# Masking the exponentials of the transposed scores on DVE instead of the scores on PE

**Trace summary.** How to read it: one execution, slowest core, us unless ns; L and a number is a source line. 1 busy time by engine, 2 the same in 40 slices (tenths; PEclk the granted TensorE clock), 3 DMA queues, 4 the chain that set the end, 5 groups by cost and what they waited for, 6 DMA issues and landing times.

```text
span 527.6 us, 8970 instructions
## 1 busy us (share of the span) xinstructions
PE 469.1 (89%) x3210; PEld 346.9 (66%) x3210; DVE 392.3 (74%) x1020; ACT 223.2 (42%) x476; POOL 278.9 (53%) x195
## 2 busy tenths in 40 slices
PE   1983879999998999898998999898999988899976
PEld 1983748676685876667585877667586864457754
DVE  4799895668777676879875676878865688785782
ACT  2730463645635426352524427343533335254540
POOL 5086091827554655393926464492927358230372
PEclk9996798999999999999998999999999999799988
DMA  9407313431464040312473040313342040602002
GB/s 254 156 2 199 81 40 71 131 81 44 96 208 96 6 104 13 78 44 65 117 228 73 18 100 5 91 31 81 116 138 71 5 99 18 161 22 102 1 0 80
DMA packets 31900, 43.88 MB, mean 83 GB/s; under 512 B 7408, under 2 KB 12400, under 8 KB 31856
## 3 DMA queue, kind: packets, MB, share of 16 engines
q1 hardware_dynamic: 27008, 37.68, 26.9%
q10 hardware_dynamic: 4848, 5.64, 3.6%
HBM read 13.80 MB, written 4.19 MB: 34 GB/s over the span
## 4 chain that ended last, share of the span: by engine, by line
PE 60%; DVE 18%; POOL 8%; issue 7%; ACT 4%; DMA 2%; SPq 0%; ACTq 0%; POOLq 0%; DVEq 0%
PE sp L489 6%; PE gp L461 6%; PE pv L533 5%; PE gp L462 5%; PE gp L463 5%; DVE sp L1086 5%; PE dn L533 5%; PE tp L513 4%; POOL ss L1415 3%; PE tp L508 3%; PE tp L474 2%; PE gp L406 2%; PE sp L406 2%; PE gp L408 2%; PE gp L407 2%
## 5 line engine op out<-in xcount | busy, mean ns | idle before, releaser
L1086 DVE CUSTOM_DVE_ANT_0 sp<-sp,mask_q 128x128 f32<-128x128 f32 (+3 forms) x256 | 121.4, 511 | 46.8 <-PE sp L489 45.0
L830 ACT ACTIVATE prob<-tp 128x512 f32<-128x512 f32 x150 | 82.4, 601 | 70.7 <-PE tp L513 67.7
L489 PE MATMUL sp<-k_stack,q_stack 96*128 96x128 f32 (+3 forms) x256 | 78.1, 360 | 17.9 <-DVE rowmax L1086 11.1
L461 PE MATMUL gp<-wqkv_hi,hT_hi 128*128 128x384 f32 x256 | 91.5, 358 | 2.3 <-ACT v L811 2.3
L462 PE MATMUL gp<-wqkv_lo,hT_hi 128*128 128x384 f32 x256 | 87.4, 342 | 0.0
L1415 POOL TENSOR_TENSOR ss<-ss,half_neg 128x32 f32<-128x32 f32 x16 | 87.1, 5443 | 0.2
L463 PE MATMUL gp<-wqkv_hi,hT_lo 128*128 128x384 f32 x256 | 87.1, 340 | 0.0
L1425 POOL TENSOR_TENSOR rot<-qk,rope_c 128x512 f32<-128x512 f32 x32 | 40.9, 1298 | 79.7 <-ACT qk L810 78.4
L810 ACT COPY qk<-gp 128x256 f32<-128x256 f32 x64 | 23.9, 374 | 109.8 <-PE gp L463 96.2
L513 PE MATMUL tp<-q_stack,k_stack 97*128 97x384 f32 (+2 forms) x240 | 67.9, 363 | 0.0
L489 PEld LDWEIGHTS sp<-k_stack,q_stack 96*128 96x128 f32 x256 | 45.5, 198 | 32.8 <-DVE rowmax L1086 24.3
(11 more groups left out here) (220 smaller groups left out, 848.3 us busy)
## 6 DMA issues: line engine op xcount, KB each, us to landing
q_stack<-qkT_hi SPq DMA_DIRECT2D x128, 64.0 KB, 2.0
k_stack<-qkT_hi SPq DMA_DIRECT2D x112, 64.0 KB, 2.0
q_stack<-qkT_lo SPq DMA_DIRECT2D x64, 64.0 KB, 2.0
x<-in_L_attn_x SPq DMA_DIRECT2D x4, 1024.0 KB, 5.5
out<-x SPq DMA_DIRECT2D x16, 256.0 KB, 2.2
k_stack<-qkT_lo SPq DMA_DIRECT2D x56, 64.0 KB, 2.0
xh<-in_L_attn_x ACTq DMA_DIRECT2D x3, 1024.0 KB, 6.3
prob<-in_L_attn_w_qkv SPq DMA_DIRECT2D x3, 384.0 KB, 5.7
```

Source lines behind the costliest of these rows:

```text
L461: pe.matmul(dst, a_hi[:, i, :], w_hi[:, i], start=(i == 0), stop=False)
L489: mm = pe.matmul(bank[:, lo:lo + width], q_st[:, j, t * P:(t + 1) * P], k_st[:, j, 0:width], start=(i == 0), stop=True, skip_group_check=True)
L830: act.activation(prob[:, v, :], tp[v % 2][:], ACT.Exp, scale=SM_SCALE).then_inc(s_exp, 1)
L1086: ins = dve.tensor_tensor_reduce(out=src, in0=src, in1=mask_q[:, N - w:N], scale=1.0, scalar=NEG, op0=ALU.add, op1=ALU.max, accum_out=m[:, ...
```

**Old kernel.**

| | before |
|---|---|
| time, median of 3 runs | 527.18 us (526.68 to 527.4) |
| time of the profiled execution | 529.4 us |
| span of the profiled execution | 527.6 us |
| PE busy | 469.1 us (89%) |
| DVE busy | 392.3 us (74%) |
| POOL busy | 278.9 us (53%) |
| ACT busy | 223.2 us (42%) |
| mask products on PE, L508, x150 | 39.4 us busy, 263 ns each |
| products of the transposed scores, L513, x240 | 67.9 us busy, 363 ns each |
| exponentials on ACT, L830, x150 | 82.4 us busy, 601 ns each |
| chain of waits, by engine | PE 60%, DVE 18%, POOL 8%, issue 7%, ACT 4% |

**Task.**

```python
# x: (4, 512, 512); 16 heads of 32
x = x + attention(layernorm(x), w_qkv, w_out, q_gamma, k_gamma)
x = x + ffn(layernorm(x), weight)

# attention: q, k, v = split(h @ w_qkv); RMS norm of q and k per head, then rotary embedding
scores = einsum('bhqd,bhkd->bhqk', q, k) / sqrt(32)
scores = where(q_idx >= k_idx, scores, -1e30)     # causal
out = softmax(scores) @ v                         # then out @ w_out

# ffn: x and weight are quantised to fp8 and back per block of 128, then x_deq @ w_deq.T
```

**Change tried.** For steps 0 to 13 the mask product is left out, and the first product of a unit starts the bank. DVE takes the minimum of the diagonal blocks of `prob` and a tile `keep_k`, which holds 3e38 where the key may be seen and 0 where it may not. It does so in three operations a step (`clear`): units 0 to 3 after the normalisation of the step before (512 elements a partition), units 4 to 7 at the end of the step (1024), units 8 and 9 within the row maxima of the next step (512). `attend` waits for these. Step 14 keeps the mask product, and the last step has its own code. `ident_bf` becomes a view of the upper halves of `ident`.

```diff
--- before.py
+++ after.py
@@ -64,6 +64,10 @@
 SCORES_AT = (0, 1, 2, 4, 5, 6, 7, 9, 10, 11, 12)
 MAX_AT = 14
 
+CLEAR_AT = 3
+CLEARS = ((0, 4, 1, 1), (4, 8, 3, 2), (8, NST, 2, 2))
+KEPT = 3e38
+
 
 def ffn_from(last):
 
@@ -104,8 +108,9 @@
         wffn_lo = sb("wffn_lo", [P, G, D], F32R)
 
         ident = sb("ident", [P, P])
-        ident_bf = sb("ident_bf", [P, P], BF16)
+        ident_bf = ident[:].bitcast(BF16).rearrange("p (n h) -> p n h", h=2)[:, :, 1]
         mask_q = sb("mask_q", [P, N], BF16)
+        keep_k = sb("keep_k", [P, P], BF16)
         ones = sb("ones", [P, HD])
         wait_v = sb("wait_v", [P, 1])
         half_neg = sb("half_neg", [P, 1])
@@ -215,6 +220,7 @@
         s_m = sem("shift_loaded")
         s_T = sem("t_scores_done")
         s_exp = sem("exp_done")
+        s_clear = sem("masked_exp_cleared")
         s_pv = sem("pv_done")
         s_dt = sem("den_transposed")
         s_dr = sem("den_reciprocal")
@@ -298,6 +304,10 @@
 
             return block_of((pv, dn)[t % 2], t // 2 * 2 + 1)
 
+        def cleared(s):
+
+            return s < G * B - 2
+
         def summed(n):
 
             return n + 1
@@ -504,20 +514,24 @@
                     pe.wait_ge(s_exp, NST * s + v - 1)
                 bank = tp[v % 2]
                 q_st, k_st = q_stack[0:SHIFT_ROW + 1, hg % 2], k_stack[0:SHIFT_ROW + 1, hg % 2]
-                n, step = len(ST_UNITS[v]), max(1, ST_UNITS[v][-1][2] // P)
-                pe.matmul(bank[:].rearrange("p (a n) -> p a n", n=P)[:, 0:(n - 1) * step + 1:step, :],
-                          mask_q[:, N - P:N], ident_bf[:].unsqueeze(1).to_broadcast([P, n, P]), start=True, stop=False,
-                          skip_group_check=True)
-                for j, kt, lo in ST_UNITS[v]:
+                if not cleared(s):
+                    n, step = len(ST_UNITS[v]), max(1, ST_UNITS[v][-1][2] // P)
+                    pe.matmul(bank[:].rearrange("p (a n) -> p a n", n=P)[:, 0:(n - 1) * step + 1:step, :],
+                              mask_q[:, N - P:N], ident_bf.unsqueeze(1).to_broadcast([P, n, P]), start=True,
+                              stop=False, skip_group_check=True)
+                for i, (j, kt, lo) in enumerate(ST_UNITS[v]):
                     width = N - kt * P
                     mm = pe.matmul(bank[:, lo:lo + width], k_st[:, j, kt * P:(kt + 1) * P],
-                                   q_st[:, j, kt * P:N], start=False, stop=True,
+                                   q_st[:, j, kt * P:N], start=(cleared(s) and i == 0), stop=True,
                                    skip_group_check=True)
                 mm.then_inc(s_T, 1)
 
             def attend(s, hg, units, need, first_chunk, last_chunk, sums=(False, True)):
 
-                pe.wait_ge(s_exp, NST * s + need)
+                if cleared(s):
+                    pe.wait_ge(s_clear, len(CLEARS) * s + (need + 3) // 4)
+                else:
+                    pe.wait_ge(s_exp, NST * s + need)
                 if first_chunk and not (isinstance(s, int) and s == 0):
                     pe.wait_ge(s_att, s)
                 by_kt = {}
@@ -556,7 +570,7 @@
                     pe.wait_ge(s_acc, summed(G * (n - 1) + 1))
                 for g in range(G):
                     mm = pe.transpose(slot[t % 2][:].bitcast(BF16)[:, g * P:(g + 1) * P],
-                                      q8[:, t % 2, g * P:(g + 1) * P], ident_bf[:])
+                                      q8[:, t % 2, g * P:(g + 1) * P], ident_bf)
                 mm.then_inc(s_qT, 1)
 
             def ffn(p, t):
@@ -607,7 +621,7 @@
                 q_st, k_st = q_stack[0:SHIFT_ROW + 1, s % 2], k_stack[0:SHIFT_ROW + 1, s % 2]
                 if kt == t:
                     pe.matmul(bank[:].rearrange("p (j n) -> p j n", n=P), mask_q[:, N - P:N],
-                              ident_bf[:].unsqueeze(1).to_broadcast([P, HG, P]), start=True, stop=False,
+                              ident_bf.unsqueeze(1).to_broadcast([P, HG, P]), start=True, stop=False,
                               skip_group_check=True)
                 for j in range(HG):
                     mm = pe.matmul(block_of(bank, j), k_st[:, j, kt * P:(kt + 1) * P], q_st[:, j, t * P:(t + 1) * P],
@@ -1087,6 +1101,13 @@
                                                    op0=ALU.add, op1=ALU.max, accum_out=m[:, j, t:t + 1])
                 ins.then_inc(s_max, 1)
 
+            def clear(s, c):
+                first, end, step, n = CLEARS[c]
+                dve.wait_ge(s_exp, NST * s + end)
+                blocks = prob[:, first:end, :].rearrange("p u (a n) -> p u a n", n=P)[:, :, 0:(n - 1) * step + 1:step, :]
+                keep = keep_k[:].unsqueeze(1).unsqueeze(1).to_broadcast([P, end - first, n, P])
+                dve.tensor_tensor(blocks, blocks, keep, ALU.min).then_inc(s_clear, 1)
+
             def normalise(s, k):
 
                 if k == 0:
@@ -1193,6 +1214,8 @@
                     quant = [2 * half, 2 * half + 1] if half in (0, 1) and not first else []
                     for u in range(NS):
                         row_max(s, hg, u)
+                        if u == CLEAR_AT and s > 0:
+                            clear(s - 1, 2)
                         if u == 5 and not (last and hg == 3):
                             qk_lo(s + 1)
                         if half == 0 and u == 0 and not first:
@@ -1211,6 +1234,7 @@
                             square_sums(s + 2)
                         if not (first and hg == 0):
                             normalise(s - 1, k)
+                    clear(s, 0)
                     if first:
                         for t in [t for (h, _), t in WFFN_AT.items() if h == hg]:
                             wffn_split(t)
@@ -1242,6 +1266,7 @@
                             h_lo(b + 1, range(TT))
                     if quant:
                         ffn_sum(b - 1, quant[1])
+                    clear(s, 1)
             dve.memset(ones[:], 1.0).then_inc(s_const_v, 1)
             dve.wait_ge(s_const_v, 1)
             dve.memset(wait_v[:], 0.0).then_inc(s_acc, 1)
@@ -1354,6 +1379,7 @@
             late_steps(0)
             row_max(s - 1, 2, 3)
             qk_lo(s)
+            clear(s - 2, 2)
             for u in range(4, NS):
                 row_max(s - 1, 2, u)
             late_x_lo(0)
@@ -1489,8 +1515,10 @@
                                base=0, channel_multiplier=1).then_inc(s_ident, 1)
             pool.wait_ge(s_ident, 1)
             step(pool.memset(f(k_stack[SHIFT_ROW:SHIFT_ROW + HD, :, :, :]), 1.0))
-            step(pool.tensor_copy(ident_bf[:], ident[:]))
             step(pool.memset(mask_q[:], 0.0))
+            step(pool.memset(keep_k[:], KEPT))
+            step(pool.affine_select(keep_k[:], keep_k[:], pattern=[[1, P]], compare_op=ALU.is_ge,
+                                    fill=0.0, base=0, channel_multiplier=-1))
             pool.affine_select(mask_q[:, N - P:N], mask_q[:, N - P:N], pattern=[[-1, P]], compare_op=ALU.is_ge,
                                fill=NEG, base=0, channel_multiplier=1).then_inc(s_const, 1)
             ln_power(0)
```

**After the run.** Slower: a run takes 7.6% more time than it did.

| | before | after |
|---|---|---|
| time, median (lowest to highest) | 526.93 us (526.42 to 527.4) | 567.09 us (564.21 to 569.47) |
| ratio, after to before | | 1.076 (95% interval 1.0705 to 1.0815) |
| span of the profiled execution | 527.6 us | 564.3 us |
| mean granted clock of PE, share of full speed | 0.968 | 0.94 |
| PE busy | 469.1 us | 477.1 us |

The change made the kernel 40 us slower. The page after: the span; busy time, share and count by engine; the chain that ended last by engine; and the groups of the row maxima, the exponentials, the score products of both kinds and the minima.

The account below looks back on a forecast made before the run. PE and DVE were taken to alternate as the bound from step 4 on. Middle batches at 3.6 us each (7.2), steps 12 and 13 (1.6) and the first batch (-1.5) gave +7.3, rounded down to +6.5: 533.7 us, range 523 to 540.

Parts of the forecast that it names:

- The side: Whole kernel: slower by over 0.2%, chance 0.67; faster by over 0.2% had 0.25, within 0.2% had 0.08.
- the first batch: Steps 0 to 3: about -1.5 us, as this batch has little of the quantising and h work.
- I take +1.0 us net per quantising step: Each step that quantises the FFN input: +1.0 us net, DVE's delays with PE's saving counted in.
- Its first parts: DVE after the normalisation: first minimum waits for exponentials until about 228.5 us; sums begin near 229.15, 1.9 us late.
- DVE's second half: End of a quantising step: with the 1.2 us minimum, DVE finishes near 237.8 us, 0.95 late, partly absorbed by slack.
- the FFN product of the next tile: PE in a quantising step: the FFN product at 230.41 us needs two of the sums that begin 1.9 us late.
- steps 5 and 9, which transpose h: The step transposing h: +1.0 us, as its rotation and sums queue behind the first minimum too.
- steps 4, 8 and 12: The step before the one that transposes h: +0.6 us.
- The estimate of 0.12 us per unit: PE's score products: leaving out a mask product saves about 0.12 us per unit, 1.2 us per step.
- The limit of 17 us for the whole: PE over 14 steps: missing mask products save at most 17 us, only where PE leads.
- the strongest way to the other side: Whole kernel: exponential waits fall into slack, half of PE's saving more than the minima costs survives; 520 us, faster 0.25.
- The other two minima: DVE: the middle minimum costs 1.2 us at the step's end, the third adds 0.65 in the DVE-paced half.

**Why the prediction was wrong.**

The side was right, the size was not: 533.7 us was forecast, 523 to 540 us as range, and 567.09 us measured. The span of the profiled execution grew by 36.7 us. Steps 4 to 13 account for 30.0 of them, where 8.8 was forecast, and the first batch (steps 0 to 3) for 7.5, where -1.5 was forecast. The parts summed to +7.3; the forecast took +6.5.

**The main cause.** Three minima were added, and the one over units 0 to 3 makes most of the loss. With it alone the kernel took 556.75 us, 28.9 us over before; with it undone and the other two kept, 534.46 us. DVE works in order. Put behind the normalisation, the minimum makes DVE wait for the exponential of unit 3, the last it needs, while the FFN sums (or the sums and h parts) that PE needs stand behind it. With only that wait left on DVE, and no masks and no minima at all, the kernel took 549.01 us, 20.6 us over the same kernel without the wait. A minimum of the same size at that place without the wait added 4.0 us. In each of the five quantising steps (6, 7, 10, 11 and 13, in which the FFN input of the batch before is quantised) PE then stops 2.5 to 2.9 us before it transposes the second tile of q8, that quantised input (14.2 us in total; before the change there was no such wait). In eight other steps, 4 and 8 above all with 1.5 us each, the product with v waits for the minimum (5.6 us in total).

**The step that failed: "I take +1.0 us net per quantising step"**. Its first parts were near. The exponential of unit 3 was put at about 228.5 us on the scale of the kernel before; by the same distance from the normalisation it ended near 228.8. The operation itself took 1.19 us instead of 0.65, so the sums began 2.6 us late, not 1.9. The end of DVE's second half was put at 237.8 us, while its own terms give 238.0 (DVE fell idle at 234.93, plus 1.9 and 1.2). But then I followed the delay only to the FFN product of the next tile, which needs two sums. The transposes of the second q8 tile stand 2.3 us earlier in PE's order and need the first sum, and before the change they started 0.15 us after that sum ended (228.14 against 227.99 us):

```profile
228.14 0.38 PE L558 MATMUL gp<-ident_bf,q 128*128 128x128 bf16 x4
```

The whole delay therefore lands on PE, as a stop of 2.9 us; PE also comes there some 0.2 us earlier, without the mask products of the two units before. Quantising steps grew by 3.0 to 4.4 us (step 6 from 28.74 to 31.72 us, step 13 from 28.21 to 32.63 us) where 1.0 was forecast; steps 5 and 9, which transpose h, by 2.4 and 3.1 us where 1.0 was forecast; steps 4, 8 and 12 by 1.6 to 1.9 us where 0.6 was forecast.

**A term that was missing: PE's clock.** Before the change the profile shows a mean granted clock of 0.968 over 527.6 us, after it 0.94 over 564.3 us. The missing share of the span is 0.032 x 527.6 = 16.9 us before and 0.06 x 564.3 = 33.9 us after, so by this estimate the clock accounts for up to about 17 of the 37 us that the span grew. The prediction had no term for it. In step 11 of the changed kernel PE stopped for 2.92 us, and behind that its clock was 0.50 and a product with v of 8 matmuls took 1.83 us, where it took 1.06 us in step 6 before the change. With the wait alone a stop of 1.82 us was followed by the same fall. The steps of the changed kernel price it: where a stop of 2.5 to 2.9 us was followed by no fall (steps 6 and 10), the second half of the step grew by 2.2 us, and where it was (steps 7, 11 and 13), by 3.6 to 3.7 us. So a fall cost about 1.5 us beside the 2.2 of the stop, by this estimate. No run took the fall away and left the stop.

**The first batch.** It was forecast 1.5 us shorter "which has little of this work". Step 4 began at 156.50 us instead of 149.02, 7.5 us late. Neither the first minimum alone (148.13 us) nor the other two alone (149.74 us) does that; it takes both. In that stretch the clock is low for longer (0.50 from 78 to 84 and from 150 to 156 us, before only from 79 to 82 us). Its mean is 0.90 up to step 4, where it was 0.94 before and 0.95 and 0.94 in the two kernels with a part of the minima. By 0.10 x 156.5 less 0.06 x 149.0, that is up to 6.7 of the 7.5 us, an estimate. Why both together lower the clock was not tested.

**What PE saves.** The estimate of 0.12 us per unit holds: two units take 0.63 us without mask products and took 0.86 us with them. The limit of 17 us for the whole was far above what came of it. With all masks of steps 0 to 13 left out and no minima the kernel took 528.38 us, ratio to before 0.9991 (0.9959 to 1.0023). PE leads in the second half of a step by a few tenths of a microsecond only; shortened, it meets DVE's sums (0.22 us) and the exponentials (0.40 us). I had written that the saving counts only where PE leads, and yet counted part of it into the net of each step. That time also closes the strongest way to the other side that the prediction named, 520 us: even with the minima for nothing there was no gain to be had.

**The other two minima.** The 1.2 us minimum at the end of the step and the 0.65 us one among the row maxima were costed at their durations, and their place is as forecast: the first half of a quantising step grew from 13.36 to 13.79 us with them, by 0.43 where 0.65 was forecast, and the second half was no longer than before. Without the first minimum they leave the kernel 6.5 us slower; the one stretch of its trace that is clearly longer is step 14 (20.90 against 18.60 us).

**What to carry to other kernels.**

An operation put into the queue of an engine that works in order costs its duration and also its wait, and the wait is passed to all that stands behind it. Here the wait cost 20.6 us and the operation 4.0. To price it, go down the list of the engine that waits for it, from the moment of the delay, and find the first instruction that needs anything from behind the new wait, not the one that looks costliest; if it starts without slack, the whole delay arrives.

Before moving work off the busiest engine, leave the work out altogether and time that. PE was busy 89% of the span, and leaving out 140 of its mask products brought nothing.

**What the runs showed of the hardware.**

With DVE's wait alone, PE stopped for 1.82 us in five steps, and each time its clock fell to half within 1.7 us of PE's restart. In the changed kernel it stopped for 2.5 to 2.9 us in the same five steps, and the clock fell behind three of these stops only. Before the change all five steps ran at full clock. So the length of a stop alone did not decide it. Where the clock fell, the products that followed stood 0.43 us apart instead of 0.23, and the stop was paid for twice.

The same 512-element minimum took 0.68 to 0.71 us in most places and 1.16 to 1.19 us in four of the five quantising steps. There GpSimd ran its two-input products of the rotary part:

```profile
400.99 3.25 POOL L331 TENSOR_TENSOR tmp<-qk,rope_s 128x256 f32<-128x256 f32 x4
```

In each of the five, one of these products was running when the minimum began, and the minimum ended 0.55 us behind it, also in step 13, where it had begun later and took only 0.82 us. By the Trainium skill (SBUF — State Buffer, "SBUF: two separate sides") a DVE operation with two SBUF inputs and a GpSimd operation that reads SBUF exclude each other on a shared pair of ports, and the one that comes second waits. The trace agrees with that in these places, though no run took GpSimd's part away. It does not agree beside GpSimd's power operation: that one (L1441, 128x32) ran from 206.29 to 211.72 us, and the minimum that began at 210.58 kept its 0.69 us.
